# Layer 0 in another order, the neighbour term of group 1 in PSUM, and row 1 begun elsewhere

### What is the reference?

```python
def layer0(x, adj, w_self, w_neigh):
    s = adj @ x[:, 0]
    s = where(sum(adj, axis=1) > 0, s, 0)
    return relu(x @ w_self.T + s[:, None] * sum(w_neigh, axis=1)[None, :])

def layer1(x, adj, W_self, b_self, W_nb, b_nb, W_comb, b_comb):
    mask = adj > 0
    agg = mask @ x / maximum(sum(mask, axis=1, keepdims=True), 1)
    combined = concatenate([x @ W_self + b_self, agg @ W_nb + b_nb], axis=-1)
    return relu(combined @ W_comb + b_comb)

x = layernorm(x + layer0(x, adj, ...))
x = layernorm(x + layer1(x, adj, ...))
```

### Which lines change?

Layer 0 is computed in the order of groups 0, 2, 3, 4, 5, 6, 7, 1, with groups 5 and 6 ahead of group 0's columns and groups 7 and 1 behind them; its PSUM banks change with it. Layer 0 of group 1 stays in `acc0` in PSUM, and TensorE adds the neighbour term there: the row of partial sums, turned by the matmul itself, times `wnparts`, which is `wnsum` on the partitions that hold parts of the sum and zero elsewhere. VectorE's `residual` of group 1 then reads `acc0`. The first two tiles' share of row 1 stands inside group 1's neighbour sums, `row_0` of groups 0 and 1 stands elsewhere, the rest of group 2's sums stands behind `row_0` of group 1, and `close_row(1)` stands ahead of group 2's `copy_sums`. ScalarE's places for casting `x1` and `y` between its conversions are moved by one or two.

```diff
+L0_ORDER = [0, 2, 3, 4, 5, 6, 7, 1]
+SPLIT_BEHIND = {0: (7, 11, 7, 13), 1: (4, 7, 7, 11), 2: (7, 10, 10, 13), 3: (11, 14, 11, 15), 4: (13, 15, 13, 15),
                 5: (15, 15, 15, 15), 6: (15, 15, 15, 15)}
...
-        L0_BANK = {g: work if g == 6 else [acc0[1], work[0]] if g == 7 else [L4, L5] for g in range(GROUPS)}
+        L0_BANK = {1: acc0, 3: work, 5: work, 7: work}
+        L0_BANK.update({g: [L4, L5] for g in range(0, GROUPS, 2)})
         L1_BANK = [L4, T, L5, L4]
-        TP_BANK = {g: [T, L5 if g else acc0[0]] for g in range(GROUPS)}
+        TP_BANK = [T, L5]
...
+            pool.dma_start(comb[:, :], comb_d).then_inc(S["comb_in"], 16)
...
+            def columns_sum(g):
                 dve.wait_ge(S["comb_ready"], g + 1)
                 turned = T[:, :].rearrange("p (k q r) -> p k r q", q=4, r=SREP)[:, :, 0:TPG, :]
                 nc.vector.tensor_reduce(sparts[:, :].rearrange("p (k r) -> p k r", r=TPG), turned, AX.X, ALU.add
                                         ).then_inc(S["comb_taken"], 1)
...
             def residual(g, tiles):
                 x = x_in[g]
-                dve.wait_ge(S["scol_ready"], g + 1)
-                dve.wait_ge(S["l0_taken"], 2 * g + 2)
+                if g == 1:
+                    dve.wait_ge(S["summed"], tiles[-1] + 1)
+                    dve.wait_ge(x_got[g], 16)
+                    for k in tiles:
+                        nc.vector.scalar_tensor_tensor(out=x[:, k * D:(k + 1) * D], in0=of_tile(acc0, k), scalar=0.0,
+                                                       in1=x[:, k * D:(k + 1) * D], op0=ALU.max, op1=ALU.add
+                                                       ).then_inc(S["u_ready"], 1)
+                    return
+                dve.wait_ge(S["scol_ready"], g + 1 if g == 0 else g)
...
+            nc.vector.tensor_scalar(wnparts[:, :], wnsum[:, :], comb[:, 0:1], None, ALU.mult
+                                    ).then_inc(S["wnparts_ready"], 1)
...
             for g in range(GROUPS):
+                if g == 2:
+                    close_row(1)
                 copy_sums(g)
-                if g == 2:
-                    close_row(1)
-                degrees(g)
+                if g == 1:
+                    residual(g, FIRST)
+                    columns_sum(g)
+                else:
+                    columns_sum(g)
+                    degrees(g)
                 if g in PAIRED:
-                    residual(g, FIRST)
+                    if g != 1:
+                        residual(g, FIRST)
                     normed(g, FIRST)
                     residual(g, LAST)
                     split_x1(g, 0)
...
                     if g == 0:
-                        take_l0(6, 0)
-                        take_l0(6, 1)
-                    take_l1(g, ALL)
-                    if g == 0:
                         take_l0(7, 0)
                         take_l0(7, 1)
+                    take_l1(g, ALL)
                     neighbour_scale(g)
...
             def layer0_products(n):
-                g, half = n // 2, n % 2
+                g, half = L0_ORDER[n // 2], n % 2
                 if n == 0:
                     pe.wait_ge(S["w0_in"], 16)
                 if g < TURNED:
-                    pe.wait_ge(S["xT_taken"], n + 1)
+                    pe.wait_ge(S["xT_taken"], 2 * g + half + 1)
                 elif half == 0:
                     pe.wait_ge(xT_got[g], 16)
-                if g == 6:
+                if g == 3:
                     pe.wait_ge(S["xT_taken"], 2 * TURNED)
-                elif n == 14:
-                    pe.wait_ge(S["bias_steps"], 1)
-                elif n == 15:
-                    pe.wait_ge(S["l0_taken"], 13)
-                elif n >= 2:
+                elif g == 1:
+                    pe.wait_ge(*((S["wscale_steps"], 1), (S["bias_steps"], 1))[half])
+                elif g == 2:
                     pe.wait_ge(S["l0_taken"], n - 1)
+                elif g > 3:
+                    pe.wait_ge(S["l0_taken"], n - 3)
                 for k in range(2):
                     for h in range(DH):
                         o = h * IW + (2 * half + k) * P
                         last = mm(L0_BANK[g][half][:, k * D:(k + 1) * D], x_turned.get(g, x0T)[:, o:o + P],
-                                  w0[:, h * D:(h + 1) * D], start=(h == 0), stop=(h == DH - 1))
+                                  w0[:, h * D:(h + 1) * D], start=(h == 0 and (k == 0 or g != 1)),
+                                  stop=(h == DH - 1 and g != 1), skip_group_check=(g == 1))
                 last.then_inc(S["l0_ready"], 1)
+            def neighbour_term(tiles):
+                pe.wait_ge(S["wnparts_ready"], 1)
+                for k in tiles:
+                    pe.wait_ge(S["srow_ready"], TPG + k + 1)
+                    mm(of_tile(acc0, k), srow[:, k * P:(k + 1) * P], wnparts[:, :], start=False, stop=True,
+                       skip_group_check=True).then_inc(S["summed"], 1)
...
             layer0_products(0)
             layer0_products(1)
             row_sums()
-            neighbour_sums(0, 0, 4)
             turn_x(2)
             turn_x(3)
-            layer0_products(2)
-            layer0_products(3)
+            neighbour_sums(0, 0, 4)
+            for n in range(2, 6):
+                layer0_products(n)
             neighbour_sums(0, 4, 10)
-            for n in range(4, 8):
-                layer0_products(n)
-            neighbour_sums(0, 10, 16)
             fold_weights()
-            neighbour_sums(0, 16, 20)
+            neighbour_sums(0, 10, 14)
+            layer0_products(6)
+            layer0_products(7)
+            neighbour_sums(0, 14, 16)
             sum_maxima()
             layer0_products(8)
             layer0_products(9)
-            neighbour_sums(0, 20, 26)
+            neighbour_sums(0, 16, 18)
+            layer0_products(10)
+            layer0_products(11)
             fold_bias()
-            neighbour_sums(0, 26, JT)
+            neighbour_sums(0, 18, JT)
             def row_until(g, j0, j1):
                 for j in range(j0, j1):
+                    if j >= TPG * (g - 1):
+                        y_of(j)
                     aggregate_row(work, g, j, j == 0, False)
             def diagonal(g):
...
             columns(0)
-            for n in range(10, 14):
-                layer0_products(n)
+            layer0_products(12)
+            layer0_products(13)
+            layer0_products(14)
+            layer0_products(15)
             neighbour_sums(1, 0, 6 * CT)
             turn_x1(0, 0)
             turn_x1(0, 1)
-            layer0_products(14)
             for k in range(TPG):
                 layer1_products(0, k)
-            layer0_products(15)
-            neighbour_sums(1, 6 * CT, JT)
+            neighbour_sums(1, 6 * CT, 13 * CT)
+            pe.wait_ge(S["l0_taken"], 14)
+            row_until(1, 0, 1)
+            neighbour_sums(1, 13 * CT, 14 * CT)
+            row_until(1, 1, 2)
+            neighbour_sums(1, 14 * CT, JT)
+            neighbour_term((0, 1))
             columns(1)
-            pe.wait_ge(S["l0_taken"], 16)
-            row_0(0, (0, 1, 2))
-            row_until(1, 0, 2)
+            neighbour_term((2, 3))
+            row_until(1, 2, TPG)
             turn_x1(1, 0)
-            row_until(1, 2, TPG)
+            pe.wait_ge(S["u_ready"], 2 * TPG)
+            row_0(0, (0, 1))
             layer1_products(1, 0)
             layer1_products(1, 1)
             turn_x1(1, 1)
-            row_0(0, (3,))
+            row_0(0, (2, 3))
             neighbour_sums(2, 0, 9 * CT)
             layer1_products(1, 2)
             layer1_products(1, 3)
             diagonal(1)
+            row_0(1, range(TPG))
             neighbour_sums(2, 9 * CT, JT)
-            row_0(1, (0,))
+            pe.wait_ge(S["own_ready"], TPG)
+            row_until(2, 0, 1)
             columns(2)
-            row_0(1, (1, 2))
-            pe.wait_ge(S["own_ready"], TPG)
-            row_until(2, 0, 6)
+            row_until(2, 1, 6)
             turn_x1(2, 0)
             row_until(2, 6, 2 * TPG)
             layer1_products(2, 0)
             layer1_products(2, 1)
-            row_0(1, (3,))
```

More of the change, by code:

```diff
@@ L37 @@
 PAIRED = (1, 2)
-SPLIT_BEHIND = {0: (8, 11, 8, 13), 1: (6, 9, 9, 12), 2: (6, 9, 10, 13), 3: (11, 14, 11, 15), 4: (13, 15, 13, 15),
+L0_ORDER = [0, 2, 3, 4, 5, 6, 7, 1]
+SPLIT_BEHIND = {0: (7, 11, 7, 13), 1: (4, 7, 7, 11), 2: (7, 10, 10, 13), 3: (11, 14, 11, 15), 4: (13, 15, 13, 15),
                 5: (15, 15, 15, 15), 6: (15, 15, 15, 15)}
@@ L103, in build @@
         wnsum = sb("wnsum", [P, D], F32)
+        wnparts = sb("wnparts", [P, D], F32)
+        comb = sb("comb", [P, 2], F32)
         biasb = sb("biasb", [P, D], F32)
@@ L150, in build @@
         names = """w0_in xc_in wn_in ident_in raw_in bcomb_in ones_set zeros_set prep xs_ready
-            turned xT_taken l0_ready l0_taken wprod_ready wprod_taken wmax_ready wsum_ready wscale_steps
```

(54 more changed lines are left out.)

### What did one profiled run look like?

The page is one execution under the profiler, slowest core; times in us unless marked ns, Lnnn a source line. Parts: engine busy times, 40 slices in busy tenths (PEclk is TensorE's granted clock), DMA queues, the critical chain, the costliest instruction groups (busy, mean ns, idle before and its releaser), DMA issues.

```text
span 357.1 us, 6890 instructions
## 1 busy us (share of the span) xinstructions
PE 338.4 (95%) x2775; PEld 267.9 (75%) x2775; DVE 205.8 (58%) x783; ACT 166.1 (46%) x205; POOL 13.8 (4%) x26
## 2 busy tenths in 40 slices
PE   8778999789999999999999999999999999999992
PEld 5566675546857967867896789678877888888882
DVE  3325796984967557436705740575026999461965
ACT  1344879788689686566574573200011233220200
POOL 8000000000000000000000300000000000000000
PEclk9999999999999999999999999999999999999998
DMA  7999999999999969996993983000000112200110
GB/s 241 412 402 409 409 406 409 410 407 396 408 404 384 411 237 345 348 336 228 339 324 136 334 322 112 1 2 2 2 0 3 59 61 93 86 33 27 51 41 30
DMA packets 23856, 80.89 MB, mean 226 GB/s; under 512 B 2720, under 2 KB 3376, under 8 KB 23824
## 3 DMA queue, kind: packets, MB, share of 16 engines
q1 hardware_dynamic: 21456, 72.16, 53.1%
q0 software_dynamic: 2368, 8.28, 6.1%
HBM read 76.24 MB, written 4.19 MB: 225 GB/s over the span
## 4 chain that ended last, share of the span: by engine, by line
PE 72%; DMA 15%; DVE 6%; ACT 4%; issue 1%; SPq 1%
PE work L719 37%; DMA arena<-adjT_dram 15%; PE acc L719 10%; PE L L768 7%; PE L L719 6%; ACT mask L233 3%; PE S L703 3%; PE T L719 2%; PE S L719 2%; PE T L768 2%; PE L L751 1%; PE T L712 1%; PE T L751 1%; DVE x1T_lo L425 1%; DVE stats L403 1%
## 5 line engine op out<-in xcount | busy, mean ns | idle before, releaser
L719 PE MATMUL work<-yhl,mask 128*128 128x256 f16 x1312 | 147.0, 273 | 0.0
L719 PEld LDWEIGHTS work<-yhl,mask 128*128 128x128 fp8e4 x1312 | 128.4, 98 | 16.3
L233 ACT ACTIVATE mask<-arena 128x1024 fp8e4<-128x1024 int32 x95 | 98.4, 1054 | 48.3 <-DMA arena<-adjT_dram 48.1
L719 PE MATMUL acc<-yhl,mask 128*128 128x256 f16 x384 | 44.8, 273 | 0.0
L719 PEld LDWEIGHTS acc<-yhl,mask 128*128 128x128 fp8e4 x384 | 37.1, 98 | 6.9 <-issue 2.5
L233 ACT ACTIVATE mask<-mask 128x1024 fp8e4<-128x1024 int32 x33 | 34.3, 1055 | 8.6 <-DMA mask<-adjT_dram 8.6
L425 DVE TENSOR_TENSOR x1T_lo<-T,x1T_hi 128x512 f16<-128x512 f32 x8 | 5.5, 690 | 56.5 <-ACT x1T_hi L238 56.5
L283 ACT ACTIVATE mask<-mask,shift,rstd 128x256 f32<-128x256 f32 x20 | 10.4, 589 | 32.6 <-DVE shift L603 32.6
L432 DVE SCALAR_TENSOR_TENSOR yhl<-L,yhl 128x256 f16<-128x256 f32 x24 | 10.2, 423 | 22.5 <-ACT yhl L244 22.4
L238 ACT CAST x1T_hi<-T 128x512 f16<-128x512 f32 x8 | 4.6, 578 | 39.5 <-PE T L751 39.5
L703 PE MATMUL S<-mask,xs 128*32 128x512 fp8e4 x256 | 18.5, 382 | 4.0 <-ACT mask L233 4.0
(11 more groups left out here) (143 smaller groups left out, 362.6 us busy)
## 6 DMA issues: line engine op xcount, KB each, us to landing
arena<-adjT_dram SPq DMA_DIRECT2D x95, 512.0 KB, 6.8
mask<-adjT_dram SPq DMA_DIRECT2D x33, 512.0 KB, 8.8
mask<-xtile_dram POOLq DMA_DIRECT2D x7, 512.0 KB, 7.2
mask<-xT_dram POOLq DMA_DIRECT2D x6, 512.0 KB, 19.9
out_dram<-mask SPq DMA_DIRECT2D x10, 256.0 KB, 2.1
mask<-xtile_dram SPq DMA_DIRECT2D x1, 512.0 KB, 3.4
mask<-wc_dram POOLq DMA_DIRECT2D x1, 512.0 KB, 15.1
out_dram<-spare SPq DMA_DIRECT2D x2, 256.0 KB, 2.8
```

The costliest lines, as they stand in the source:

```text
L233: nc.scalar.activation(mask8[:, o:o + CT * IW], stage[slot_of(n)], ACT.Sign, saturate=False).then_inc(S["mask_ready"], 1)
L719: last = mm(dst, mask8[:, o:o + P], yhl[:, (2 * j + part) * D:(2 * j + part + 1) * D], start=(clear and part == 0), stop=(stop and part == ...
```

### What were the times without the change?

| | before |
|---|---|
| median of 3 runs | 359.41 us |
| the profiled execution | 358.94 us |
| its span | 357.1 us |
| TensorE busy | 338.4 us (95%) |
| VectorE busy | 205.8 us (58%) |
| ScalarE busy | 166.1 us (46%) |
| granted clock of TensorE, mean | 0.996 |

### Did it help?

The kernel now needs 0.59% more time.

| | before | after |
|---|---|---|
| median | 359.99 us (15 runs, 358.08 to 362.17) | 361.55 us (15 runs, 359.68 to 364.09) |
| ratio | | 1.0059, 95% interval 1.0037 to 1.0080 |
| the profiled execution | 358.94 us, span 357.1 | 364.09 us, span 362.2 |
| granted clock, mean | 0.996 | 0.990 |

What follows compares the result with a forecast made beforehand. From about 110 us TensorE is always busy, so its work plus earlier idle time sets the end. The terms -0.7 + 2 - 0.5 = +0.8 us on about 359.4; the forecast was 360.0 us, range 357.6 to 362.0.

Steps and rivals of the forecast that it cites:

- late sums: Group 2: row 0 of group 1, 3.5 us, stands before the rest of the sums, which end about 2.7 us later.
- the closing of row 1 leaving the chain: Group 2, copied sums to turn of x1: loses 1.65 us; 6.7 us remain, against 5.7 us of filling work.
- new waits of 1.4, 0.7 and 0.7 us: Group 2: waits expected on TensorE because its filling work is shorter than the chain, against 0.4 us before.
- about 2 us: Group 2: the loss expected from the new waits with their tails, entered as +2 in the sum.
- -0.5 for what VectorE may save: Last term of the sum: 0.5 us taken off for possible VectorE savings, with no place in the kernel named.
- the two other terms: The sum's -0.7 us for group 1 and +2 us for group 2's new waits.
- the last mask of group 1 still comes when it came: Head: the arrival of group 1's last mask was expected unchanged, so no time was entered for it.
- gain of 0.7 us: Group 1: gained by the diagonal of row 1, as VectorE is spared work and later waits shrink.
- the neighbour term costs what the rows moved ahead save: Group 1: four added f32 products cost 1.8 us of TensorE, cancelling the 1.8 us of row 1 moved ahead.
- the wait at group 1's first turn stays: Group 1: row 0 moves behind the first turn, and the 1.43 us wait there stays about as long.
- layer 0 of one more group fits into the head's waits: Head: 3.63 us moves ahead of group 0's columns into mask waits, group 0's sums ending where they did.
- The way to the other side: Group 2: if its masks come late anyway, row 0 fills that wait, no new waits, 358.2 us; no chance given.

### Why was the prediction too small?

**The outcome and its cause.** The prediction said slower by 0.6 us (360.0 us), with 79% for a difference within 1%. The change made 361.55 us of 359.99, by the ratio 2.1 us (1.3 to 2.9). Direction and range held; the size was under a third. The main cause is the new order in group 2: row 0 of group 1 (3.5 us of TensorE) ahead of the rest of group 2's neighbour sums. Put into the old kernel alone, with row 1's closing moved as in the change, it measured a ratio of 1.0063; with this order and the cast places of group 2 taken out of the changed kernel, the ratio fell from 1.0065 to 1.0000.

**The mechanism of group 2 was forecast well.** The prediction named late sums (about 2.7 us), the closing of row 1 leaving the chain, and new waits of 1.4, 0.7 and 0.7 us against 0.4 us before. Measured from ScalarE's last conversion of group 1, the copy of the sums starts 2.7 us later (28.22 us behind it against 25.48), and the waits are 1.43, 0.56 and 0.43 us; the third is no longer than the one before. Group 2 as a whole lost 2.2 us from diagonal to diagonal, where "about 2 us" had been written.

**The first failed step: half a microsecond taken off for nothing.** The sum ended in "-0.5 for what VectorE may save". No row stood behind it; what VectorE is spared was already in the two other terms. No run shows it: from row 2's diagonal to row 3's both kernels take 25.52 us, and from row 4's to the end 195.9 us. Without it the same sum is +1.3 us. The forecast of 360.0 us lay another 0.2 us under the sum, which gives 360.2 us. By the traces, from the last mask of group 1 to row 3, the change costs 1.5 us: 2.2 us lost in group 2 less 0.75 us gained before it.

**The second: what the head does to the masks.** The prediction held that "the last mask of group 1 still comes when it came". Counted from that mask its gain of 0.7 us is there to a tenth: the diagonal of row 1 starts 20.06 us after the last conversion of group 1, 20.81 us before, 0.75 us sooner, in every profile within 0.04 us. But the times do not show it clearly. With only group 2 put back the ratio should have been 0.998 (0.75 us of 359.4), and it was 1.0000 (0.9983 to 1.0018); with row 1 still closed first it was 0.9994 (0.9972 to 1.0015), which allows it. The last conversion itself started at 61.6 to 63.3 us in seven profiles of the changed head, mean 62.3, against 61.4 to 62.1 us in three of the old one, mean 61.7; and from row 3's diagonal to row 4's, where the prediction expected no change, those seven took 30.0 us or more and the three 29.4, 29.6 and 30.2. These two can hold the rest of the 2.1 us, but their ranges overlap, and the rest is within the interval of the ratio.

The changed head loads a small table, `comb`, 128 rows of 8 bytes, in front of the turned tiles of `x`, a load in the diff that the prediction gave no price. In the seven profiles with it there group 0's last conversion started at 41.0 to 42.7 us, against 40.7 to 40.95 us in the three with the old head. With that load moved behind the others, and group 2 put back, the ratio was 0.9951. That the load delays the masks is likely but not shown: in its one profile the conversion came at 41.38 us, still later than with the old head. The Trainium skill's page "DMA: Bandwidth & Descriptors", section "Specifications", says that transfers under 512 B fall off the line rate; no run here shows what these 8-byte rows took by themselves.

**A third point, unseen.** The change moved ScalarE's cast of group 2's `x1` one conversion later, which the prediction passed over. While `x1` is late this seems to cost nothing: the old kernel with the new order and the old cast places lost 2.5 us in group 2, the changed kernel 2.2. With the order put back it cost 0.8 us: the diagonal of row 2 stood 44.14 us after ScalarE's last conversion of group 1 with the cast behind conversion 7 of group 3, and 43.35 us with it behind conversion 6. The cast had stood behind a chunk that came late. The two edits belong together, and undoing one alone hid the gain before row 1.

**The rest of the sum.** That the neighbour term costs what the rows moved ahead save, 1.8 us: it took 1.8 us. That the wait at group 1's first turn stays: 1.43 us both times. That layer 0 of one more group fits into the head's waits: TensorE is busy for 9.26 us in 10 to 20 us, 7.56 before, and the columns of group 0 start 2.0 us after their last conversion starts, 2.2 before. What was not foreseen: group 1's sums now end 1.3 us after ScalarE's last conversion ends, where it was 0.6 us before, because the second of the two rows of row 1 stands right ahead of the last of them.

**The way to the other side** was that group 2's masks come late in any case, so that row 0 fills a wait. They did not: the last conversion of group 2 starts at 85.26 us, and the rest of its sums at 89.02 us, with no wait for a mask.

### What carries over to other kernels?

Work of a long queue used as filler belongs behind the step that starts a dependent chain, not ahead of it: 3.5 us moved ahead of the sums cost 2.2 us, since the same work had filled the chain's own latency. Read each edit of a diff for its place in the engines' queues, the small load and the cast too, and give each a price or say that it has none. And when a part is put back to test it, put back what was tuned with it; count stages from the event that varies between executions (here the last mask of group 1), and differences of some 0.01 us become readable where the times spread over 3 us. Then look at that event too: what a change does to it drops out of such a count.

### What did the runs show of the hardware?

**Two queues shared the DMA engines evenly.** In the kernel before, SyncE's queue loads the adjacency and GpSimd's the tiles of `x` and the weights. While both had loads under way, conversions of chunks of 512 KB came 2.55 us apart (25.53, 28.09, 30.63 us), and tiles of `x` of 512 KB landed 2.55 us apart too (25.47, 28.03, 30.56 us). When GpSimd's loads had ended (33.14 us) the conversions came 1.28 us apart (34.31, 35.59, 36.87 us), at about 410 GB/s in both. The Trainium skill's page "DMA: Bandwidth & Descriptors", section "Queues, rings and completion order", says that each DMA engine takes turns among the queues that have work for it; the trace agrees.

**A low clock after a wait of 2 us.** In the profiled execution after, TensorE waited 2.05 us for group 4's `x1`, and 1.1 us later the granted clock fell to the lower level (1.2 GHz) for 3.4 us; a layer-1 matmul then took 0.63 instead of 0.38 us. TensorE had not been idle for more than 0.6 us since 97.3 us.

```profile
159.43 0.39 PE L800 MATMUL L<-w_hi,x1T_hi 128*128 128x512 f16 x1 [2.05 <-DVE x1T_lo L444]
...
162.16 0.63 PE L800 MATMUL T<-w_hi,x1T_hi 128*128 128x512 f16 x1
```

The matmuls started 0.43 us apart instead of 0.215, so eight or so of them lost 1.7 us (the layer-1 products took 6.88 us from the first start to the diagonal, 5.18 before), and the first product started 2.2 us later behind the turn: together the 3.9 us that this execution lost between the diagonals of rows 3 and 4 (33.30 us, 29.39 before). The wait came from a chunk of group 5 that ScalarE converted at 157.12 us, ahead of the cast of `x1`, whose turn had started at 154.60 us. With waits of 0.39 to 1.35 us at this place, in six other profiles, the granted clock stayed at the higher level.
